# Moving the last unit's four value products into that unit, with a buffer of its own for the adjacency and one group's transposes split two and two

### Which function is being tuned?

```python
# layer 0
q, k, v = x @ Wq.T, x @ Wk.T, x @ Wv.T + bv
scores = einsum('bqhd,bkhd->bhqk', q, k) * 384 ** -0.5 + 2 * adj
scores = where(any(scores != 0, axis=-1), scores, -inf)
x = layernorm(x + (nan_to_num(softmax(scores)) @ v) @ Wo.T + bo)
# layer 1
q, k, v = x @ Wq + bq, x @ Wk + bk, x @ Wv + bv
scores = einsum('bqhd,bkhd->bhqk', q, k) / sqrt(32) + beta * adj
scores = where(adj > 0, scores, -9e15)
x = layernorm(x + softmax(scores) @ v)
```

### What was edited?

The four v products of unit (1,1) leave slots 25 to 46 of unit (1,0) and stand in slots 0, 1, 2 and 4 of unit (1,1). The second group of unit (0,0) was "wide": VectorE turned 12 of its 16 tiles and TensorE 4; now it is 8 and 8 as in the other groups, and 4 blocks fewer move by DMA for each part. The adjacency rows have a buffer of their own; in unit (0,1) they are loaded ahead of the weights, and the three weights of layer 1 are loaded and split earlier. In the last group ScalarE copies 11 tiles in place of 7 and VectorE 5 in place of 9; some slots of the last unit are shifted by one or two.

```diff
     (1, 0): [
         ...
-        ("x", "next", 1, 23), ("v", "next", 0, 25), ("x", "next", 2, 27), ("v", "next", 1, 28), ("v", "next", 2, 29),
-        ("x", "next", 3, 29), ("k", "next", 0, 33), ("q", "next", 0, 37), ("q", "next", 1, 40), ("k", "next", 1, 46),
-        ("v", "next", 3, 46)],
+        ("x", "next", 1, 23), ("x", "next", 2, 27), ("x", "next", 3, 29), ("k", "next", 0, 33), ("q", "next", 0, 37),
+        ("q", "next", 1, 40), ("k", "next", 1, 46)],
     (1, 1): [
-        ("q", "own", 2, 1), ("n", "post", 0, 13), ("k", "own", 2, 16), ("n", "post", 1, 18), ("n", "post", 2, 25),
-        ("n", "post", 3, 27), ("m", "own", 0, 42), ("m", "own", 1, 42)],
+        ("v", "own", 0, 0), ("v", "own", 1, 1), ("v", "own", 2, 2), ("q", "own", 2, 3), ("v", "own", 3, 4),
+        ("n", "post", 0, 14), ("k", "own", 2, 16), ("n", "post", 1, 20), ("n", "post", 2, 24), ("n", "post", 3, 26),
+        ("m", "own", 0, 41), ("m", "own", 1, 45)],
 }
-NORM_SLOT = 39
+NORM_SLOT = 38
-NORMED_SLOT = 41
+NORMED_SLOT = 39
-WIDE_WEIGH_AT = (6, 12, 14)
-EARLY_SLOT = 4
-LAST_WEIGH_AT = (4, 8, 9)
-LATE_AT = (41, 43)
-LATE_COPY_AT = (41, 45)
+LAST_WEIGH_AT = (5, 8, 9)
+LATE_AT = (40, 43)
+LATE_COPY_AT = (41, 43)
-LAST_ON_ACT = (33, 36, 39, 40, 42, 45, 47)
-EARLY_STATS_AT = (44, 45)
-WIDE = (1,)
+LAST_ON_ACT = (35, 36, 38, 39, 40, 41, 42, 44, 45, 46, 47)
+EARLY_STATS_AT = (46, 47)
...
 def swapped_on_dve(unit, t):
     g = t // (GH * C)
-    return moves(unit, g) and t % GH < (3 if is_wide(unit, g) else 2)
+    return moves(unit, g) and t % GH < 2
...
-        adj_raw = raw[:, 0:2 * N].rearrange("p (c n) -> p c n", c=2)
+        adj_raw = sb("adj_raw", [2, N])
-        moved_probs = sb("moved_probs", [C, 3 * GH, C, HD])
+        moved_probs = sb("moved_probs", [C, 2 * GH, C, HD])
...
             # DMAs of a unit (SyncE)
+                if nxt is not None:
+                    load_adj(nxt, 0)
                 if switching:
-                    sp.wait_ge(bias_out.sem, bias_out.at(own, C))
-                    load_raw_weight(6)
-                elif nxt is not None:
-                    load_adj(nxt, 0)
+                    load_raw_weight(7)
                 move_group(own, 0)
                 if starting:
                     ...
+                    load_raw_weight(6)
                 if switching:
-                    load_raw_weight(7)
                     load_raw_weight(8)
                 move_group(own, 1)
                 ...
-                    if switching:
-                        sp.wait_ge(w_pool_out.sem, 7)
-                        load_adj(nxt, 0)
                     load_adj(nxt, 1)
...
             # a unit on GpSimd
                 elif post.layer == 0:
+                    if switching:
+                        split_weight(6)
                     find_live_rows(post)
                     ...
                     if switching:
-                        split_weight(6)
+                        split_weight(7)
                     for g in range(G):
                         att_lo_part(post, g)
                     if switching:
-                        split_weight(7)
+                        split_weight(8)
                 ...
                 if switching:
-                    pool.wait_ge(normed.sem, normed.at(post, C))
-                    split_weight(8)
                     add_output_bias(own)
```

More of the change, by code:

```diff
@@ L140, in nth_group @@
     return G * (B * unit.layer + unit.graph) + g
-def is_wide(unit, g):
-    return nth_group(unit, g) in WIDE
 def bank(unit, t):
@@ L155, in place @@
     g, wave = t // (GH * C), t // GH % C
-    if is_wide(unit, g):
-        h = (t + (1, 2, 0, 3)[wave]) % GH
-        return g, wave // 2 * 2 + (wave + h) % 2, h
     return g, wave, (t + wave // 2 * 2) % GH
@@ L169, in swapped_on_dve, with swapped_chunks, turned_chunks @@
     g = t // (GH * C)
-    return moves(unit, g) and t % GH < (3 if is_wide(unit, g) else 2)
[L173 to L181, removed]
+    return moves(unit, g) and t % GH < 2
+def swapped_chunks(h):
     return slice(0, 2) if h < 2 else slice(2, C)
-def turned_chunks(unit, g, h):
-    if is_wide(unit, g):
-        return slice(0, 1) if h < 2 else slice(C - 1, C)
+def turned_chunks(h):
     return slice(2, C) if h < 2 else slice(0, 2)
@@ L194, in run_of_swapped @@
     g, chunk, h = place(unit, t)
-    chunks = swapped_chunks(unit, g, h)
+    chunks = swapped_chunks(h)
     return (chunks.stop - chunks.start) * h + chunk - chunks.start
@@ L205, in home_of_turned @@
         return (None, n - 3 * GH) if n >= 3 * GH else (region, n)
-    if is_wide(unit, g):
-        return None, h
     return (None, 2 * h + chunk - 2) if h < 2 else (region, 2 * GH + 2 * (h - 2) + chunk)
@@ L424, in weigh_slots @@
                 return LAST_WEIGH_AT
-            its_slots = WIDE_WEIGH_AT if is_wide(unit, g) else WEIGH_AT
-            return (EARLY_SLOT, *its_slots[1:]) if nth_group(unit, g) + 1 in WIDE else its_slots
+            return WEIGH_AT
         def key(kind, unit, i):
@@ L537, in load_adj @@
                     sp.wait_ge(bias_out.sem, bias_out.at(unit, 2 * half))
-                sp.dma_start(adj_raw, nodes(adj, unit)[:, 2 * half:2 * half + 2, :]).then_inc(raw_loaded.sem, DMA)
+                sp.dma_start(adj_raw[:], nodes(adj, unit)[:, 2 * half:2 * half + 2, :]).then_inc(raw_loaded.sem, DMA)
             def load_xin(graph):
@@ L571, in move_group @@
                     sp.wait_ge(o_ready.sem, o_ready.at(unit, 2 * g))
-                runs = slice(0, (3 if is_wide(unit, g) else 2) * GH)
+                runs = slice(0, 2 * GH)
                 for a in range(C):
                     for kq in range(C):
-                        sp.dma_start(moved_probs[HD * kq:HD * kq + HD, a, runs].rearrange("p r c q -> p (r c q)"),
+                        sp.dma_start(moved_probs[HD * kq:HD * kq + HD, a].rearrange("p r c q -> p (r c q)"),
                                      swapped[HD * a:HD * a + HD, parity, kq, runs].rearrange("p r c q -> p (r c q)"))\
@@ L667, in make_bias @@
                 before = unit.before()
-                last_wave = c // 2 * 2 + 1 if is_wide(before, G - 1) else c
-                covered = GH * (WAVES - C + last_wave + 1)
+                covered = GH * (WAVES - C + c + 1)
                 if maxed.begun(before, covered):
@@ L964, in turned_of @@
             def turned_of(unit, g, kc, h):
-                if is_wide(unit, g):
-                    return turned_probs[:, kc, h]
                 if h < 2:
@@ L979, in weigh_turned @@
                     for h in range(GH):
-                        mm = pe.matmul(sum_at(unit, g, h, turned_chunks(unit, g, h)),
+                        mm = pe.matmul(sum_at(unit, g, h, turned_chunks(h)),
                                        value(nth_group(unit, g), kc, h), turned_of(unit, g, kc, h),
@@ L985, in weigh_moved @@
             def weigh_moved(unit, g):
-                n, runs = nth_group(unit, g), 3 if is_wide(unit, g) else 2
+                n = nth_group(unit, g)
                 pe.wait_ge(moved[n % 2].sem, C * C * DMA * (n // 2 + 1))
@@ L990, in weigh_moved @@
                     for h in range(GH):
-                        of = moved_probs[:, :, runs * h:runs * h + runs, kc].rearrange("p a e q -> p e a q")
-                        to = sum_at(unit, g, h, swapped_chunks(unit, g, h))
-                        mm = pe.matmul(to.rearrange("p (e a q) -> p e a q", e=runs, a=C), value(n, kc, h), of,
+                        of = moved_probs[:, :, 2 * h:2 * h + 2, kc].rearrange("p a e q -> p e a q")
+                        to = sum_at(unit, g, h, swapped_chunks(h))
+                        mm = pe.matmul(to.rearrange("p (e a q) -> p e a q", e=2, a=C), value(n, kc, h), of,
                                        start=(kc == 0), stop=(kc == C - 1))
@@ L1193, in maxima @@
                 if t % GH == 0 and g == 0:
-                    last_chunk = max(place(unit, n)[1] for n in range(t, t + GH))
-                    dve.wait_ge(bias_out.sem, bias_out.at(unit, last_chunk + 1))
+                    dve.wait_ge(bias_out.sem, bias_out.at(unit, chunk + 1))
                 if t % GH == 0 and swap_out_until(unit, t):
@@ L1339, in unit @@
                     for t in range(slot - slot % GH, slot - slot % GH + GH):
-                        if swapped_on_dve(own, t) and swap_slot(t) == slot:
+                        if swapped_on_dve(own, t) and t - t % 2 == slot:
                             swap(own, t)
```

### What did one profiled run look like?

How to read it: one execution, slowest core, us unless ns; L and a number is a source line. 1 busy time by engine, 2 the same in 40 slices (tenths; PEclk the granted TensorE clock), 3 DMA queues, 4 the chain that set the end, 5 groups by cost and what they waited for, 6 DMA issues and landing times.

```text
span 280.8 us, 6415 instructions; the slowest of 8 cores (279.1 to 280.8 us)
## 1 busy us (share of the span) xinstructions
PE 263.4 (94%) x2168; PEld 176.5 (63%) x2168; DVE 225.0 (80%) x591; ACT 226.7 (81%) x554; POOL 114.3 (41%) x106
## 2 busy tenths in 40 slices
PE   7999997999999999899999998999999999999990
PEld 7778673767575676577667546768657655545670
DVE  1293899997539899795698699977977889999893
ACT  4467997998769996687687989588978999989642
POOL 1299958120436742666557433121341402020142
PEclk9999999999999999999999999999999999999995
DMA  6965577699486474278047437208527509448113
GB/s 155 295 151 167 168 172 162 153 202 211 126 205 147 91 169 127 85 162 214 27 126 175 127 75 170 58 1 187 116 77 168 131 4 207 96 101 199 58 59 113
DMA packets 18688, 38.17 MB, mean 136 GB/s; under 512 B 4320, under 2 KB 10208, under 8 KB 18656
## 3 DMA queue, kind: packets, MB, share of 16 engines
q1 hardware_dynamic: 17712, 37.18, 53.8%
q10 hardware_dynamic: 944, 0.59, 0.8%
HBM read 12.06 MB, written 1.57 MB: 49 GB/s over the span
## 4 chain that ended last, share of the span: by engine, by line
PE 70%; ACT 7%; DVE 7%; issue 4%; DMA 4%; SPq 4%; POOL 2%; ACTq 0%; DVEq 0%
PE ps_work L818 25%; PE ps_s L943 14%; PE ps_work L952 13%; PE ps_work L993 7%; PE ps_work L980 6%; ACT minus_s L1099 4%; SPq L575 4%; DMA oT<-in_L_gnn_Wk_dram 3%; DVE swapped L1220 2%; DMA raw<-in_L_gnn_Wq_dram 2%; ACT turned_probs L1106 1%; POOL w_lo L644 1%; DVE stats L1301 1%; PE ps_work L859 1%; POOL w_hi L642 1%
## 5 line engine op out<-in xcount | busy, mean ns | idle before, releaser
L1099 ACT ACTIVATE minus_s<-minus_s,minus_max 128x512 f32<-128x512 f32 x192 | 137.3, 717 | 16.1 <-DVE minus_max L1200 15.5
L1200 DVE CUSTOM_DVE_ANT_0 minus_s<-ps_s,bias 128x512 f32<-128x512 f32 x192 | 123.1, 682 | 28.7 <-PE ps_s L943 22.1
L1220 DVE STREAM_TRANSPOSE swapped<-minus_s 128x512 f32<-128x512 f32 x92 | 60.2, 687 | 3.3 <-ACT minus_s L1099 3.3
L952 PE MATMUL ps_work<-ident,minus_s 128*128 128x128 f32 x384 | 58.2, 279 | 4.9 <-ACT minus_s L1099 2.7
L952 PEld LDWEIGHTS ps_work<-ident,minus_s 128*128 128x128 f32 x384 | 42.9, 140 | 31.2 <-issue 17.0
L943 PE MATMUL ps_s<-k_sb,q_sb 32*128 32x512 f32 x384 | 58.1, 639 | 0.1
L1099 ACT ACTIVATION_READ_ACCUMULATOR minus_s<-minus_s,minus_max 128x1 f32 x192 | 37.1, 193 | 0.0
L1106 ACT ACTIVATE swapped<-ps_work 128x512 f32<-128x512 f32 x45 | 26.5, 588 | 4.7 <-PE ps_work L952 4.6
L1106 ACT ACTIVATE turned_probs<-ps_work 128x512 f32<-128x512 f32 x44 | 25.9, 589 | 1.8 <-PE ps_work L980 1.8
L679 POOL TENSOR_SCALAR bias<-raw 128x512 f32<-128x512 f32 x8 | 15.5, 1935 | 21.7 <-DMA raw<-in_adj_dram 13.3
L943 PEld LDWEIGHTS ps_s<-k_sb,q_sb 32*128 32x128 f32 x384 | 16.8, 183 | 9.8 <-issue 6.0
(11 more groups left out here) (107 smaller groups left out, 380.5 us busy)
## 6 DMA issues: line engine op xcount, KB each, us to landing
moved_probs<-swapped SPq DMA_DIRECT2D x160, 128.0 KB, 2.4
raw<-in_adj_dram SPq DMA_DIRECT2D x7, 512.0 KB, 3.9
moved_probs<-swapped SPq DMA_DIRECT2D x16, 192.0 KB, 4.1
x_rows<-in_x_dram SPq DMA_DIRECT2D x2, 768.0 KB, 7.9
out_dram<-x_rows SPq DMA_DIRECT2D x7, 192.0 KB, 1.9
moved_probs<-in_x_turned_dram SPq DMA_DIRECT2D x3, 256.0 KB, 5.1
scratch<-in_x_turned_dram SPq DMA_DIRECT2D x1, 768.0 KB, 5.1
moved_probs<-in_L_gnn_Wv_dram SPq DMA_DIRECT2D x1, 576.0 KB, 9.4
```

The source lines that it names most:

```text
L952: mm = pe.transpose(to[:, P * kc:P * kc + P], probs[:, t // GH % HELD, t % GH, P * kc:P * kc + P], ident[:])
L1099: act.activation(probs[:, t // GH % HELD, t % GH, :], minus_s[:, t // GH % HELD, t % GH, :], ACT.Exp, bias=minus_max[at], scale=-1.0, accu ...
L1200: dve.tensor_tensor_reduce(minus_s[:, t // GH % HELD, t % GH, :], ps_s[:, bank(unit, t), :], bias[:, chunk, :], -1.0, BIG, ALU.add, ALU.mi ...
L1220: dve.transpose(swapped[:, n % 2, :, run_of_swapped(unit, t)].rearrange("p k c q -> p c k q"), probs[:, t // GH % HELD, t % GH, :].rearran ...
```

### How long did it take before?

| what | value |
|---|---|
| median of 3 runs | 283.29 us (283.14 to 284.13) |
| the profiled execution: its own time, its span | 282.63 us, 280.8 us |
| PE busy | 263.4 us (94%) |
| ACT busy | 226.7 us (81%) |
| DVE busy | 225.0 us (80%) |
| POOL busy | 114.3 us (41%) |
| chain that ended last, by engine | PE 70%, ACT 7%, DVE 7%, issue 4%, DMA 4%, SPq 4%, POOL 2% |

### What was expected?

TensorE was taken to set the pace late in unit (1,0), ScalarE and VectorE in unit (1,1). The terms -6 + 5.3 + 0.5 + 0 gave about -0.2, with some more from a relieved VectorE: 282.8 us, range 279.8 to 286.0.

### What happened to the run time?

Change in run time: +2.2%.

The changed kernel takes 290.35 us (median of 4 runs, 289.37 and up) where the kernel before took 283.71 in the same job: 1.0222 times, 95% interval 1.0188 to 1.0255. It is slower, by about 6.3 us; the interval lies wholly above 1. On the slowest core the span is 7.4 us longer (288.2 us, core 6, for 280.8, core 1) and TensorE has 4.1 us more of busy time (267.5 for 263.4); the rest is time in which it waits, and 6.8 us in its middle ran at half the clock.

What follows compares the result with a forecast made beforehand.

Steps and rivals of the forecast that it cites:

- The adjacency buffer and the earlier weights, put at 0: Adjacency buffer and earlier weights remove waits that TensorE hardly shows; together with the last group's shifted copies, 0 us.
- -6 us in unit (1,0), as VectorE and ScalarE have 3.4 us of room in each 20: Late slots of unit (1,0): TensorE sets the pace, so nearly all of the four products' 6.5 us comes off, -6.
- +5 to +5.5 us in unit (1,1), as the products hold back the scores: Unit (1,1), five slots: only 1 to 1.5 us of slack; VectorE and ScalarE don't catch up, +5 to +5.5 us.
- +0.5 us for the group that is no longer wide: Wide group of unit (0,0): four more TensorE transposes, +1.8 us, fill 1.5 us of idle TensorE, so +0.5 us.
- The way to slower that I named: No slack in the last unit (+6.5), transposes fully on TensorE's path (+1.8), -6 won: 285.6 us; chance of slower 0.28.

### Why was the prediction wrong?

**The main cause.** Two things made the kernel about 6.3 us slower, and undoing both made it 282.59 us, 0.9968 times the time before. First, a VectorE normalisation of 128x384 (fp32, SBUF to SBUF) now runs into a GpSimd addition of 3.47 us and takes 3.27 us in place of 0.47; with the one wait put back that kept them apart the kernel took 286.82 us, 1.011 times the kernel before in place of 1.022, some 3 us less. Second, the four value products hold back the scores in the first slots of unit (1,1); moved alone, in the kernel before, they made it 287.43 us against 283.37, as VectorE waited 4.13 and 2.00 us for scores there.

**The adjacency buffer and the earlier weights, put at 0.** This step failed, and it hid some 3 us. I read the reordering of GpSimd's work as a matter of waits for TensorE, found that TensorE showed hardly any, and stopped. The diff also removed a line by which GpSimd waited for VectorE's last normalisation before it touched SBUF again. No data dependence asked for it, as the two engines work on different rows, and in the trace of before it shows only as 0.93 us of idle GpSimd, an engine 41% busy. But it kept a long GpSimd instruction off a VectorE instruction that is held up beside one, and that this happens stood in the same trace: near its end a normalisation under a GpSimd addition takes 1.06 us in place of 0.47, on all eight cores. VectorE's stall then went to ScalarE (2.42 us idle at the next exponential) and to TensorE (2.21 us idle). On five of the eight cores the clock also fell to half for 3.4 us behind a new gap of TensorE, near 127 us (two), near 195 us (two) or at both (one).

**-6 us in unit (1,0), as VectorE and ScalarE have 3.4 us of room in each 20.** This term was mis-sized, and it is the larger miss. The four products are 6.4 to 6.8 us of TensorE's time (four times 1.69 is 6.8, not 6.5) and the path did lie on TensorE, but with the products left out altogether the cores were only 1.2 us faster, and with them moved the stretch from slot 28 of unit (1,0) to slot 4 of unit (1,1) was 1.6 to 2.5 us shorter. The room of VectorE was an average over 20 us. Where three of the four products stood, VectorE normalises rows, takes statistics and swaps as well: from 188 to 194 us it went to 5.35 us busy of 6, and TensorE stood idle for 1.8 us of the 6. With the wait of the first cause put back and the transposes of x set two slots later, TensorE's wait for the normalised rows fell from 3.2 to 0.3 us, and the kernel was no faster (288.65 us, 1.016 times the kernel before, against 1.011 without the shift), as another result of VectorE came in as the wait. Whether VectorE's load stops TensorE there, or only the order of its work, was not tested. The clock took a part as well. From slot 28 of unit (1,0) to the first slot of (1,1) the kernel before takes 28.7 us; with the products moved alone it was 27.0 us on the six cores where the clock held, and 28.1 and 29.4 us on the two where it fell to half near 190 us.

**+5 to +5.5 us in unit (1,1), as the products hold back the scores.** This was right in kind and nearly in size. Between slots 4 and 12 the exponentials fell back by 5.3 us in the changed kernel and by 5.4 with the products moved alone; by the spans of whole cores the products cost about 4.8 us there. VectorE waited 4.13 and 2.00 us for two waves of scores (0.67 and 0.19 before) and never caught up, since VectorE and ScalarE are both busy for 9 to 10 of every 10 us from 220 to 260 us in the kernel before.

**+0.5 us for the group that is no longer wide.** It came to nothing: the next unit's first exponential came 2.5 us later (75.7 us against 73.2), and by its slot 4 that was gone (82.0 us against 82.2). With all else of the change kept and both causes undone the kernel was 0.3% faster than before, so this miss did not matter.

The way to slower that I named (no slack in unit (1,1), transposes fully on the path, 285.6 us) was not the one that came. The two things that were missed, some 3 us where the two instructions meet and 3.5 to 4.8 us of gain that did not exist, cover the distance from 282.8 us to the measured time.

### What carries over to other kernels?

- A wait that no data asks for may be keeping two engines apart. Before taking one out, look at what each engine will then run at the same moment, and above all at a long GpSimd instruction beside a VectorE tensor_scalar from SBUF to SBUF. Compare the durations of equal instructions in the trace at hand: one that is longer under a GpSimd instruction is the warning. If they must overlap, cut the GpSimd work: four parts of about 1 us held VectorE up by 0.33 us in place of 2.8 and gave the same time as the wait.
- What taking work off the pacing engine is worth can be bounded by the next engine's room in those very microseconds. Read it in windows of a few us; a mean over 20 us said 6 where 1.2 to 2.5 came off.
- Work moved ahead of the instructions that feed the pacing engines costs most of its length, here 4.8 to 5.3 of 6.4 us. Where one engine's order is fixed, four products of 1.6 us in five slots of about 1.1 us can't be hidden.

### What did the runs show of the hardware?

- A VectorE tensor_scalar of 128x384, fp32, in SBUF took 0.47 us alone, 3.27 us when it started 0.4 us into a GpSimd instruction of 3.47 us, 1.06 us under one of 1.27 us, and 0.80 us when the long one was cut into four of about 1 us. The wait is inside the instruction's own duration: the profile shows VectorE busy, with no releaser, so it is found by comparing durations of equal instructions, not by the lists of waits. The Trainium skill, "VectorE: DVE Perf Modes", section "Mode 2×_2P — use both read ports for one tensor", says that an fp32 tensor_scalar from SBUF to SBUF reads its one tensor by both ports and makes two results a cycle, and that a tensor_tensor can't, as its second source takes the other port. The trace agrees, in what is left to do when GpSimd ends: the normalisation ends 0.22 us behind it for 384 columns, and a tensor_tensor with both sources in SBUF, held in the same way, 0.28 us for 256 columns and 0.55 us for 512, so about 0.57 ns a column against 1.08.
- Not every VectorE instruction is held. The tensor_tensor of 128x256 just named took 0.78 us in place of 0.43 (changed kernel, last slots, all eight cores). But in the kernel before, the score instruction, which reads PSUM and SBUF, took 0.69 us both with and without a GpSimd instruction of over 0.8 us already running (506 such cases), and the block transposes of 128x512, from SBUF to SBUF, stayed under 0.72 us (271 cases).
- The granted clock fell to half for 3.4 us (on some cores 6.8) behind gaps of 0.6 and 1.9 us in TensorE's work, with 1.6 us of work between them, on some cores and not on others of the same run. In the kernel before, whose longest gaps between 100 and 260 us are 1.0 to 1.1 us, it held on all eight. With the products moved alone, the two cores on which it fell near 190 us had spans of 285.3 and 285.8 us; the other six had 282.4 to 284.1.
